# The front part by halves of 512 tokens, and another order of work inside the tile loop

**Trace summary.** The page is one execution under the profiler, slowest core; times in us unless marked ns, Lnnn a source line. Parts: engine busy times, 40 slices in busy tenths (PEclk is TensorE's granted clock), DMA queues, the critical chain, the costliest instruction groups (busy, mean ns, idle before and its releaser), DMA issues.

```text
span 3515.3 us, 41272 instructions
## 1 busy us (share of the span) xinstructions
PE 2503.3 (71%) x15792; PEld 1412.6 (40%) x15792; DVE 1911.5 (54%) x2931; ACT 1629.3 (46%) x2507; POOL 955.4 (27%) x420
## 2 busy tenths in 40 slices
PE   3576776867768667776777767787677866778776
PEld 2243334433434434343344433444334433344433
DVE  4237456374564646556464565636556374563654
ACT  3236544364443744446344463445534365443543
POOL 0004142041411414124140332403324042330532
PEclk7688988988889888898888888898888988889898
DMA  1000000100001000010000001000010000000010
GB/s 54 0 28 18 21 19 5 37 16 23 17 4 38 17 25 16 2 40 15 26 16 29 15 12 28 15 31 15 9 30 12 31 18 18 22 8 28 20 34 14
DMA packets 47143, 72.48 MB, mean 21 GB/s; under 512 B 6224, under 2 KB 22992, under 8 KB 46672
## 3 DMA queue, kind: packets, MB, share of 16 engines
q1 hardware_dynamic: 46928, 69.57, 7.5%
HBM read 33.90 MB, written 4.19 MB: 11 GB/s over the span
## 4 chain that ended last, share of the span: by engine, by line
PE 48%; DVE 21%; ACT 15%; issue 12%; POOL 3%; SPq 0%; DMA 0%; DVEq 0%; POOLq 0%; ACTq 0%
PE ps L347 7%; PE ps L507 6%; ACT big L706 5%; PE ps L650 5%; PE ps L623 4%; PE ps L353 3%; PE ps L546 3%; PE ps L519 3%; ACT L706 3%; PE ps L608 3%; PE ps L656 2%; PE ps L547 2%; PE ps L591 2%; PE ps L569 2%; DVE big L1270 2%
## 5 line engine op out<-in xcount | busy, mean ns | idle before, releaser
L706 ACT ACTIVATE big<-ps 128x512 f32<-128x512 f32 x896 | 498.6, 596 | 691.8 <-PE ps L546 282.8
L1392 POOL TENSOR_TENSOR work<-work,big 128x1024 f32<-128x1024 f32 x128 | 346.2, 2705 | 1613.8 <-DVE big L1270 1594.5
L1388 POOL TENSOR_TENSOR work<-work,rden 128x1024 f32<-128x1024 f32 x128 | 248.9, 1945 | 648.5 <-DVE rden L1292 648.5
L1275 DVE TENSOR_REDUCE ssq<-big 128x16 f32<-128x1024 f32 x128 | 154.8, 1210 | 324.2 <-ACT big L706 324.2
L1396 POOL TENSOR_TENSOR work<-work,rn 128x1024 f32<-128x1024 f32 x128 | 299.5, 2339 | 61.6 <-ACT rn L706 54.7
L608 PE MATMUL ps<-layer_w,h_s 128*128 128x512 f32 x256 | 165.8, 734 | 172.1 <-ACT big L706 170.2
L1290 DVE TENSOR_REDUCE den<-work 128x8 f32<-128x1024 f32 x128 | 155.5, 1215 | 235.2 <-ACT work L706 234.5
L591 PE MATMUL ps<-big,v_shift 128*64 128x64 f32 x2048 | 168.9, 242 | 99.1 <-ACT big L706 99.1
L1283 DVE TENSOR_REDUCE top_s<-ps 128x8 f32<-128x1024 f32 x128 | 155.4, 1214 | 127.5 <-PE ps L569 127.5
L347 PE MATMUL ps<-z_c,front_w 128*128 128x512 f32 x256 | 156.7, 743 | 87.3 <-DVE z_c L1078 47.0
L591 PEld LDWEIGHTS ps<-big,v_shift 128*64 128x64 f32 x2048 | 153.0, 155 | 133.3 <-issue 133.3
(11 more groups left out here) (214 smaller groups left out, 4908.9 us busy)
## 6 DMA issues: line engine op xcount, KB each, us to landing
v_shift<-v_win SPq DMA_DIRECT2D x240, 128.0 KB, 2.3
mlp_w<-in_mlps SPq DMA_DIRECT2D x16, 533.0 KB, 5.1
layer_w<-in_layers SPq DMA_DIRECT2D x32, 256.0 KB, 3.5
layer_w<-in_layers SPq DMA_DIRECT2D x16, 512.0 KB, 5.4
x_in<-in_x SPq DMA_DIRECT2D x8, 512.0 KB, 4.7
out<-work SPq DMA_DIRECT2D x8, 512.0 KB, 3.7
big<-in_table SPq DMA_DIRECT2D x1, 2048.0 KB, 10.0
front_w<-in_front SPq DMA_DIRECT2D x1, 1408.0 KB, 5.7
```

What stands on the lines that cost most here:

```text
L706: return nc.scalar.activation(out, in_, func, **more)
L1388: add(p, p, each(rden[:, i % 2, :], P), ALU.mult).then_inc(p_norm.sem, 1)
L1392: add(rot[:, i % 2, :], rot[:, i % 2, :], rot_sin, ALU.add).then_inc(rot_sum.sem, 1)
```

**Starting point.**

| | before |
|---|---|
| time, median of three | 3514.89 us |
| profiled execution, its own time | 3517.12 us |
| its span | 3515.3 us |
| granted TensorE clock, mean | 0.866 |
| TensorE matmul busy | 2503.3 us (71%), 15792 instructions |
| VectorE busy | 1911.5 us (54%), 2931 instructions |
| ScalarE busy | 1629.3 us (46%), 2507 instructions |
| GpSimd busy | 955.4 us (27%), 420 instructions |
| ScalarE table loads | 136, 1283 ns each |
| chain that ended last | PE 48%, DVE 21%, ACT 15%, issue 12%, POOL 3% |

**Task.**

```python
# x: (8, 1024, 128)
# part 1: time mixing (LayerNorm, shift, k/v/r projections, a recurrence over tokens), then channel mixing
x = x + sigmoid(r) * wkv(u, k, v)        # wkv: lax.scan over the 1024 tokens
x = x + sigmoid(h @ Wcr.T) * (square(relu(h @ Wck.T)) @ Wcv.T)
# part 2: three cycles on the normalised x: a net of four products with gelu, a signed swap of channel blocks
for _ in range(3):
    c = sigmoid(gelu(gelu(gelu(h @ w1) @ w2) @ w3) @ w4)
    h = h + (0.1 + ar * (0.7 * g + 0.3 * c)) * twist(h)
# part 3: attention over all 1024 tokens with cos and sin of the angles that q and k make
theta = (x @ Wq.T + bq) / wavelength + phase
p = softmax(cos(theta_q) @ cos(theta_k).T + sin(theta_q) @ sin(theta_k).T)
# part 4: two layers of local attention (8 heads, windows of 64) and a gated MLP
for l in range(2):
    q, k, v = split(shift(x) @ wqkv[l])
    q, k = rotary(l2norm(q)), rotary(l2norm(k))
    x = x + local_attention(q, k, v) @ wo[l]
    x = x + mlp(layernorm(shift(x)))
```

**Patch.** First, every engine's `block0` is written by halves `c` = 0, 1 of 512 tokens, each with its own PSUM bank and signals. Half 0 stands at place `n` of the calls of `next(aside)` and half 1 at `n + 1`, where before both stood at one place and the next was left empty. The three scans over the tokens take the last column of half 0 as the start of half 1. VectorE's steps of the recurrence, which had a place each, stand several in one place. The first place of the three cycles moves from 31 to 25, that of channel mixing from 61 to 55.

```diff
+        CYCLE_0, SECOND, OUT0 = 25, 25 + 10 * CYCLES, 48 + 10 * CYCLES
+        def cols(c, by=0):
+            return slice(by + c * HALF, by + (c + 1) * HALF)
+        class Place:
+            def __init__(self):
+                self.now = 0
+            def until(self, n):
+                while self.now < n:
+                    self.now += 1
+                    yield
...
 # TensorE, channel mixing
                 for j in range(4):
-                    if j:
-                        pe.wait_ge(kc_relu.sem, kc_relu.at(b, j))
-                    two(6, w("wck")[:, j * P:(j + 1) * P], z_c[:, :]).then_inc(kc_ps.sem, 1)
-                    yield
-                    yield
+                    for c in range(2):
+                        yield from place.until(SECOND + 9 + 2 * j + c)
+                        if j:
+                            pe.wait_ge(kc_relu.sem, kc_relu.at(b, 2 * j - 1 + c))
+                        else:
+                            pe.wait_ge(mix2.sem, mix2.at(b, c + 1))
+                        product(w("wck")[:, j * P:(j + 1) * P], z_c, c).then_inc(kc_ps.sem, 1)
...
 # ScalarE, first step of a cycle
-                    yield
-                    act.wait_ge(cn_ps.sem, cn_ps.at(b, 5 * cy + 1))
-                    fn(halves(k_c[:, :]), both(6), ACT.Gelu, bias=v("cn_b1")).then_inc(cn_sb.sem, 1)
-                    yield
+                    for c in range(2):
+                        yield from place.until(at + 1 + c)
+                        act.wait_ge(cn_ps.sem, cn_ps.at(b, 10 * cy + c + 1))
+                        fn(k_c[:, cols(c)], ps[:, 6 + c, :], ACT.Gelu, bias=v("cn_b1")).then_inc(cn_sb.sem, 1)
...
 # VectorE, four steps of the recurrence
-                tt(top[:, 0:T], top[:, 0:T], h_pad[:, 0:T], ALU.add).then_inc(wkv.sem, 1)
-                yield
...
+                for c in range(2):
+                    yield from place.until(19 + c)
+                    step = wkv[c]
+                    dve.wait_ge(wkv_ln.sem, wkv_ln.at(b, c + 1))
+                    tt(top[:, cols(c)], top[:, cols(c)], h_pad[:, cols(c)], ALU.add).then_inc(step.sem, 1)
+                    dve.wait_ge(step.sem, step.at(b, 5))
+                    dve.wait_ge(r_ps.sem, r_ps.at(b, 2))
+                    tt(z_c[:, cols(c)], k_c[:, cols(c)], top[:, cols(c)], ALU.subtract).then_inc(step.sem, 1)
+                    dve.wait_ge(step.sem, step.at(b, 6))
+                    ts_(e_a[:, cols(c)], z_c[:, cols(c)], -1.0, 0.0, ALU.mult, ALU.min).then_inc(step.sem, 1)
+                    ts_(e_b[:, cols(c)], z_c[:, cols(c)], 0.0, None, ALU.min).then_inc(step.sem, 1)
```

Second, inside a slot of the tile loop TensorE turns q and k ahead of the first piece of front work instead of behind it, and ScalarE's order changes:

```diff
 # TensorE
                     if n < NT:
                         project(n)
-                    next(aside, None)
                     if 1 <= n <= NT:
                         turn_qk(n - 1)
...
                         mask_bank(n - 1, 3)
+                    next(aside, None)
 # ScalarE
                 for n in range(SLOTS):
+                    if n >= 2:
+                        exps(n - 2)
                     if n < NT:
                         square(n)
-                    next(aside, None)
                     if 1 <= n <= NT:
                         take_qk(n - 1)
                     if n < NT:
+                        norms(n)
+                    next(aside, None)
+                    if n < NT:
                         take_v(n)
                     next(aside, None)
-                    if n < NT:
-                        norms(n)
                     if n >= 2:
                         take_p(n - 2)
                     next(aside, None)
                     if n >= 2:
                         take_o(n - 2)
-                    if 1 <= n <= NT:
-                        exps(n - 1)
                     next(aside, None)
```

More of the change, by code:

```diff
@@ L356, in _, with turn4 @@
             pe.wait_ge(ready0.sem, 1)
+            def turn4(c, tiles):
+                for i in range(4):
+                    last = nc.tensor.transpose(ps[:, 6 + c, i * P:(i + 1) * P], tiles(4 * c + i), ident)
+                return last
             def block0(b):
-                for _ in range(6):
-                    yield
-                pe.wait_ge(hn_t.sem, hn_t.at(b, 1))
-                turn8(6, lambda i: hn_tt[:, i, :]).then_inc(hn_ps.sem, 1)
-                yield
-                yield
@@ L379, in block0, with product @@
[L379 to L386, removed]
+                place = Place()
+                def product(lhsT, rhs, c):
+                    return mm(ps[:, 6 + c, :], lhsT, rhs[:, cols(c)], start=True, stop=True)
+                for c in range(2):
+                    yield from place.until(6 + c)
+                    pe.wait_ge(hn_t.sem, hn_t.at(b, 1))
+                    turn4(c, lambda i: hn_tt[:, i, :]).then_inc(hn_ps.sem, 1)
@@ new lines, in block0 @@
+                for c in range(2):
+                    yield from place.until(8 + c)
+                    pe.wait_ge(h_c.sem, h_c.at(b, c + 1))
+                    turn4(c, lambda i: xn_tt[:, i, :]).then_inc(xn_ps.sem, 1)
+                for c in range(2):
+                    yield from place.until(11 + c)
+                    pe.wait_ge(xn_c.sem, xn_c.at(b, c + 1))
+                    pe.wait_ge(mixed.sem, mixed.at(b, c + 1))
+                    product(w("wk"), z_c, c).then_inc(k_ps.sem, 1)
@@ new lines, in block0 @@
+                for c in range(2):
+                    yield from place.until(13 + c)
+                    pe.wait_ge(k_sb.sem, k_sb.at(b, c + 1))
+                    product(w("wv"), z_c, c).then_inc(v_ps.sem, 1)
+                for c in range(2):
+                    yield from place.until(15 + c)
+                    pe.wait_ge(v_sb.sem, v_sb.at(b, c + 1))
+                    product(w("wr"), z_c, c).then_inc(r_ps.sem, 1)
+                yield from place.until(17)
+                pe.wait_ge(r_sb.sem, r_sb.at(b, 2))
@@ L476, in block0 @@
[L476 to L486, removed]
@@ L487, in block0 @@
-                last.then_inc(va_ps.sem, 1)
+                    at = CYCLE_0 + 10 * cy
+                    for c in range(2):
+                        yield from place.until(at + c)
+                        if cy:
+                            pe.wait_ge(cycle[c].sem, cycle[c].at(b, 3 * cy))
+                        else:
+                            pe.wait_ge(gc_sb.sem, gc_sb.at(b, 3))
+                            pe.wait_ge(wkv[c].sem, wkv[c].at(b, 15))
+                        product(w("cn1"), xn, c).then_inc(cn_ps.sem, 1)
@@ new lines, in block0 @@
+                    for c in range(2):
+                        yield from place.until(at + 2 + c)
+                        pe.wait_ge(cn_sb.sem, cn_sb.at(b, 8 * cy + c + 1))
+                        for q in range(2):
+                            lo = c * HALF + q * 256
+                            last = mm(ps[q * 64:(q + 1) * 64, 6 + c, 0:256], w("cn2"), k_c[:, lo:lo + 256], start=True, stop=True)
+                        last.then_inc(cn_ps.sem, 1)
+                    for c in range(2):
+                        yield from place.until(at + 4 + c)
+                        pe.wait_ge(cn_sb.sem, cn_sb.at(b, 8 * cy + 2 + c + 1))
+                        for h in range(2):
+                            at_p = c * 64 + h * 32
+                            last = mm(ps[at_p:at_p + 32, 6 + c, 256:HALF], cn3_low[:, :] if h else w("cn3")[:, 0:32],
+                                      v_c[:, c * 256:(c + 1) * 256], start=True, stop=True)
+                        last.then_inc(cn_ps.sem, 1)
@@ new lines, in block0 @@
+                    for c in range(2):
+                        yield from place.until(at + 6 + c)
+                        pe.wait_ge(cn_sb.sem, cn_sb.at(b, 8 * cy + 4 + c + 1))
+                        rows = slice(c * 64, (c + 1) * 64)
+                        for h in range(2):
+                            last = mm(ps[:, 6 + c, h * 256:(h + 1) * 256], cn4_half[rows, h, :], aa[rows, 0:256], start=True, stop=True)
+                        last.then_inc(cn_ps.sem, 1)
+                    for c in range(2):
+                        yield from place.until(at + 8 + c)
+                        pe.wait_ge(cn_sb.sem, cn_sb.at(b, 8 * cy + 6 + c + 1))
+                        product(twist, xn, c).then_inc(cn_ps.sem, 1)
@@ new lines, in block0 @@
+                for c in range(2):
+                    yield from place.until(SECOND + 17 + c)
+                    pe.wait_ge(kc_relu.sem, kc_relu.at(b, 7 + c))
+                    product(w("wcr"), z_c, c).then_inc(rc_ps.sem, 1)
+                for c in range(2):
+                    yield from place.until(SECOND + 19 + c)
+                    pe.wait_ge(rc_sb.sem, rc_sb.at(b, c + 1))
+                    for j in range(4):
+                        pe.wait_ge(kc_sq.sem, kc_sq.at(b, 2 * j + c + 1))
+                        last = mm(ps[:, 6 + c, :], w("wcv")[:, j * P:(j + 1) * P], relus[j][:, cols(c)], start=(j == 0), stop=(j == 3))
+                    last.then_inc(vv_ps.sem, 1)
```

(131 more changed lines are left out.)

547 lines of the change are left out of this document (194 added, 353 removed).

**Outcome.** The kernel now needs 3.5% less time.

The changed kernel took 3391.8 us (median of four, 3391.03 to 3392.35) against 3514.97 us (median of four); the ratio is 0.9649, with a 95% interval of 0.9633 to 0.9666. Of all the executions told of here one is left out of medians and ratios: an execution of the kernel with both halves at one place that took 3566.6 us at a granted clock of 0.767, where its three fellows had 0.862 to 0.863.

What follows compares the result with a forecast made beforehand. The prediction held that most front work lies on the path, with engines waiting for each other. From 3515 us it took 30 us for the first batch and 14 us for the loop: about 3471 us, range 3395 to 3540 us.

Steps and rivals of the forecast that it cites:

- The term for the start: First batch's front part, standing alone: halves let VectorE, ScalarE and TensorE overlap in cycles and recurrence, about 30 us less.
- the loop's term: Main loop beside the tiles: shorter waits against 5 us added work per engine and batch; 2 us less a batch, 14 us over seven.
- front work in the loop: Main loop, batches with front work: it costs about 115 us a batch against 155 us alone, so most lies on the path.
- the strongest way to a slower kernel: VectorE's recurrence crowded into three tiles, cut operations and table loads on the path: 10 us a batch, 3555 us; slower: chance 0.23.
- The expected balance of table loads: Tile loop: Exp and norms sharing one stretch saves about as many loads as the cycles' longer stay in the tiles adds.

**Why the prediction missed.**

The prediction had the direction right and the size wrong: 44 us less were forecast (3471 us, range 3395 to 3540), 123 us less were measured (3391.8 us).

**The main cause of the measured outcome is the cutting of the front part's operations into halves of 512 tokens, one place of the loop apart.** With the tile loop's old order put back, so that only the front part is changed, the kernel took 3411.5 us against 3520.4 us, 109 us less; with the tile order changed alone it took 3493.8 us, 27 us less. 43 us of the gain fall into the start, where the front part stands alone, and 82 us beside the tiles. With both halves at one place and all else kept, the kernel took 3455.6 us: the start was still 42 us shorter, but 62 of the 82 us were gone. The start and the distance between the halves are thus 105 of the 123 us. TensorE's busy time hardly moved (2503 us before, 2496 us after); what went is its idle time, 1012 us before and 895 us after. One thing stays joined to the halves in all these runs: the recurrence's steps are gathered into fewer places. No run gathers whole operations.

More was to be had: the change also starts the cycles six places earlier, at place 25, right behind the recurrence. With that start put back at place 31 and all else kept the kernel took 3299.5 us, and with the old tile order too 3294.3 us.

**The term for the start, 30 us, was too small: it measured 43 us.** That VectorE and ScalarE work on one half while TensorE has the other was right for the three cycles (51.5 us to 30.6 us), channel mixing (46.1 us to 30.7 us) and the attention's inputs (32.3 us to 26.2 us). Missed was the granted clock, which rose from 0.67 to 0.92 in the cycles as TensorE's idle time there fell from 19 to 4 us: a whole product of 1024 columns took 3.77 us, or 2.0 us at the high clock, and a half 1.14 us. In the recurrence, where a gain was counted, there was none: its last 10 us are a chain of VectorE operations in both kernels, and halves of one engine's chain hide nothing.

**The step that failed most is the loop's term, 2 us a batch: it measured 11.7 us a batch, 82 us in all.** It set "each wait is shorter by half an operation" against 5 us of added work per engine and batch, and let them nearly cancel. The added work was even larger than forecast, 15 us a batch on VectorE and 11 us on ScalarE: about 50 added operations a batch on VectorE and 43 on ScalarE, near the 40 that were counted, but at 0.30 and 0.16 us each instead of 0.13 and 0.14 us. The waits were worth more than that and the forecast together. Finer pieces matter here, and not only finer operations: with both halves at one place, operations and signals halved, the kernel took 3455.6 us and the loop gained 20 us instead of 82 us. The likely reason is that in engines that work in order a long piece of front work holds up the tile, and the tile's other engines behind it; the runs show the price, 62 us, and not each such wait. How much of the added work lay on the path is not shown either: VectorE's share of the chain that ended last rose from 21% to 26%, while TensorE's fell from 48% to 41%.

A slip in the reasoning before that term changed nothing: front work in the loop was put at about 115 us a batch, and its own figures give 429 - 275 - 35 = 119 us.

**The move of the cycles from place 31 to 25 entered only as table loads, and it cost 92 us.** The prediction named the recurrence crowded into three tiles as the strongest way to a slower kernel, at 10 us a batch. That price was right for those tiles: from tile 1 to tile 4 of the first layer a batch took 43.8 us before and 53.6 us after. What the prediction left out is that the tiles behind the gathered recurrence are freed: with the cycles at place 31 they gave the 10 us back (48.6 to 38.7 us), and the first layer's eight tiles took 106.7 us as before. With the cycles at 25 they gave back under 2 us, and the eight tiles took 115.0 us. The missing slack behind the recurrence shows as a wait: TensorE idled 56.0 us ahead of the cycles' first products for its last step before, 57.3 us after, and 10.8 us, those of the start alone, with the cycles at place 31 or at 29, which took 3299.5 and 3317.9 us. That wait is 46.5 of the 92 us. As channel mixing and the attention's inputs move with the cycles, the rest is not put down to one cause.

**The tile order was counted as even, and it is nearly so.** Alone it gave 27 us (3493.8 us against 3520.4 us), with the halves and the cycles at place 25 some 20 us (3411.5 to 3391.8 us), and with the cycles at place 31 nothing (3294.3 us without it, 3299.5 us with it). In the last batch, without front work, it changed 0.2 us. The expected balance of table loads did not hold: 28 more, 36 us of ScalarE, while the kernel became faster. Of all loads the order alone saved 7 (219 to 212), while the new front part with the old order had 49 more (268), of which the order then saved 21 (247). The Trainium skill, ScalarE: Activation LUTs, section "What ACT_TABLE_LOAD costs", puts a load at about 1283 ns and a pipeline drain of about 1380 ns beside it. The trace agrees with the first (1283 ns) and shows no gap for the second: in the kernel after a load ran from 659.33 us for 1.28 us, the operation before it had ended at 659.31 us, and the one after it began at 660.62 us.

**What to carry to other kernels.**

When one stage's work is woven between another's on engines that work in order, cut it into small pieces and spread them one place apart; the cost of more instructions (about 0.16 us each on ScalarE and 0.30 us on VectorE here) was smaller than what the waits behind long pieces cost. Then look at the gap between a long chain on one engine and the first place at which another engine needs its end: here a start of the cycles six places later was worth 92 us, three quarters of what the whole change brought, and half of that is the wait for the chain's end. Price such a weave by the idle time that front operations cause on the busiest engine, not by their own durations, and look at all its groups: a wait taken away ahead of one product (172.1 to 81.8 us) came back ahead of others when the tile order was changed alone.

**What the runs showed of the hardware.**

VectorE and GpSimd hold each other up. The timeline of the kernel after (VectorE's and GpSimd's instructions, two answers):

```profile
675.43 2.72 DVE L1114 TENSOR_TENSOR z_c<-k_c,top 128x512 f32<-128x512 f32 x1
678.19 2.01 DVE L1116 TENSOR_SCALAR e_a<-z_c 128x512 f32<-128x512 f32 x1
680.12 0.41 DVE L1117 TENSOR_SCALAR e_b<-z_c 128x512 f32<-128x512 f32 x1
```

```profile
674.88 2.73 POOL L1393 TENSOR_TENSOR work<-work,big 128x1024 f32<-128x1024 f32 x1 [1.54 <-DVE big L1270]
677.69 2.23 POOL L1397 TENSOR_TENSOR work<-work,rn 128x1024 f32<-128x1024 f32 x1
```

Line 1114 has a median of 693 ns over its 16 runs and took 2.72 us here, ending at 678.15 us, behind GpSimd's end at 677.61 us; line 1116 has a median of 428 ns, took 2.01 us and ended within 0.3 us of GpSimd's next end. GpSimd's own two took 2.73 and 2.23 us here, and 2.36 and 1.90 us at 855.72 and 858.15 us. The Trainium skill, SBUF — State Buffer, section "SBUF: two separate sides", says that a GpSimd operation and a VectorE operation in a two-port mode, or with two SBUF inputs where the GpSimd operation reads SBUF, take a shared pair of ports in turn and for a whole instruction. The rows agree to within 0.2 us for line 1114, which has two inputs in SBUF; line 1116 has one, and no row says in which mode it ran. An operation that starts at a bad moment costs some 2 us more, whatever its length: the halved `z_c` takes 0.69 us at its shortest and 2.73 us at its longest, and the whole one of 1024 tokens took 1.22 and 3.26 us before the change. Two halves can each meet such a moment: their mean was 1580 ns, that of the whole operation 3003 ns.
